# Target attention on eight cores: the scores of a group of eight pairs in one burst of matmuls

## The chip, the cores and the metric

The kernel runs on the 8 cores of one Trainium2 chip. Each core takes an eighth of the users (128 of 1024), and the cores do not exchange anything. The time is that of the slowest core, in microseconds (us) on the device. TensorE is called PE in the rows, VectorE DVE, ScalarE ACT, GpSimd POOL and SyncE SP; PEld is the loading of PE's weights.

## What is computed

For each user there are a query of 128 values, 200 keys of 128 values and a mask of 200 entries. A small network of three layers scores every key, a masked softmax turns the scores into weights, and the weighted keys are summed:

```python
q = query[:, None, :]
att_in = jnp.concatenate([qe, keys, qe - keys, qe * keys], axis=-1)   # qe: q broadcast over the keys
h = jax.nn.relu(att_in @ W1 + b1)          # 512 -> 256
h = jax.nn.relu(h @ W2 + b2)               # 256 -> 128
scores = (h @ W3 + b3)[..., 0]             # 128 -> 1
scores = jnp.where(mask_bool, scores, jnp.float32(-10000.0))
probs = jax.nn.softmax(scores, axis=-1) * mask_bool.astype(scores.dtype)
...
user_interest = jnp.einsum('bn,bnd->bd', probs, keys)
```

## The kernel before

A core works on 64 pairs of users; one pair has 2 x 200 = 400 columns (W). Pairs are gathered into nine groups, `GROUPS = (8, 8, 8, 8, 8, 8, 8, 4, 4)`, called g0 to g8 below. A softmax is taken over a whole group at once.

The order of the work is written out by hand. Every engine runs the same loop over steps t, and in a step it does the pieces that are due by a table of lags. PE in step t does layer 1 of pair t-2 (L719: two halves of W1 by two users, 4 matmuls, which are 8 in the trace, since each 4-byte matmul shows as two), then layer 2 of pair t-5 (L741: 6 matmuls of 400 columns from a high and a low part of layer 1's output), then scores if any are due. ACT in step t does the exponentials of a group if due (L475), the copy to the high part of pair t-3 (`high1`, L452), the relu of layer 1 of pair t-2 (L443, 4 instructions) and, from pair 16 on, the relu of layer 2 of pair t-5 (`hidden_layer2`, L458). DVE in step t makes the weights of layer 1 for pair t (L539), hides masked scores and finds the top if a group is due (L581, L587), does the relu of layer 2 for pairs below 16 (L565), the masked exponentials (`sums`, L597), the weighted sum of keys of an earlier pair (`pool_keys`, L623) and the low part of pair t-3 (`low1`, L556). The engines meet only at semaphores, so each may run ahead of the others as far as the buffers allow: three of layer 1's weights, two each of the two layers' PSUM banks.

The scores: the four quadrants of 32 rows of one PSUM bank hold the scores of four pairs. `score(pair)` at L745 issues 4 matmuls of 128x32 weights on 400 columns, one to each quadrant; they run side by side. The weights are a window of 32 columns in `w3_window`, zero but for one column, and the window's place selects the row of the quadrant that is written; a group of eight has two rows, and the second row's matmuls add to the first's. `SCORE_STEP` makes it due at every fourth pair, 7 steps after that pair (6 from g5 on). So a group of eight gets its first row four steps ahead of its second: 16 bursts of four matmuls (8 in the trace) in all. The last one (pair 63) stands behind the loop.

The layer 2 outputs wait in `hidden2`, which has `HIDDEN2_BUFS = 8` buffers; the relu that fills one waits on `scores_done` for the burst that read the old content. The exponentials of a group have two buffers in `exps`. When a group's masked exponentials are ready, SP writes them to DRAM and reads them back spread over the partitions (L352, L363), for DVE's `pool_keys`; for the last seven pairs of g6 POOL and ACT do that work (L405, L466), and for g7 and g8 PE spreads them (L782).

## Time and profile before

| | us |
|---|---|
| Median of 3 runs | 197.33 (197.31 to 197.88) |
| The profiled execution | 197.07 |
| Its span on the slowest core (core 7) | 195.3 |
| Spans of the eight cores | 191.6 to 195.3 |
| PE busy | 184.7 (95%) |
| DVE busy | 176.1 (90%) |
| ACT busy | 170.2 (87%) |

The span runs from the first to the last instruction of the core; 1.8 us of the execution lie around it. A matmul's time in the trace includes the time in which its results drain, and overlaps the next one; what a matmul costs PE is read from the distance between starts.

### The profile page before, as it was taken

The page shows a single profiled execution, that of the slowest core. Times are in us where ns is not written, and L with a number is a line of the kernel's source. Part 1 is how long each engine was busy: PE and PEld are TensorE (multiplying, and loading weights), DVE is VectorE, ACT ScalarE, POOL GpSimd, SP SyncE. Part 2 cuts the span into 40 slices and gives each one's busy share as a digit, 9 for nine tenths or more (in the row PEclk, how much of TensorE's full clock was granted, in tenths as well). Part 3 has the DMA queues.
Part 4 walks back from the last instruction along what each step waited for, and adds up shares of the span by engine and source line. Part 5 has one row for each costly group of instructions (what it writes and reads, how often), then busy time and mean ns, then how long its engine had stood idle before and what let it go on. Part 6 is the DMA issues. An engine that isn't in the chain of part 4 may idle for free.

```text
span 195.3 us, 3695 instructions; the slowest of 8 cores (191.6 to 195.3 us)
## 1 busy us (share of the span) xinstructions
PE 184.7 (95%) x1077; PEld 165.9 (85%) x1077; DVE 176.1 (90%) x536; ACT 170.2 (87%) x433; POOL 7.8 (4%) x12
## 2 busy tenths in 40 slices
PE   7499999999999999999999999999999999999960
PEld 7389998989898998989898989988998989898430
DVE  0479998999989999899999999999999999988785
ACT  3159997979789899989999899989998999898575
POOL 2000000000000000000000000000000000000173
PEclk9879999999999999999999999999999999999997
DMA  6899999997370005700170028200760075002740
GB/s 134 231 284 299 333 330 343 337 328 232 69 273 4 0 6 76 264 0 5 44 291 5 7 27 201 117 3 3 88 254 3 3 138 204 0 0 30 178 149 3
DMA packets 7892, 25.86 MB, mean 132 GB/s; under 512 B 1480, under 2 KB 2240, under 8 KB 7872
## 3 DMA queue, kind: packets, MB, share of 16 engines
q1 hardware_dynamic: 7728, 25.41, 44.6%
q10 hardware_dynamic: 144, 0.20, 0.6%
q8 instruction: 9, 0.15, 0.3%
q14 instruction: 11, 0.09, 0.1%
HBM read 25.46 MB, written 0.16 MB: 131 GB/s over the span
## 4 chain that ended last, share of the span: by engine, by line
PE 82%; DMA 8%; POOL 2%; ACT 2%; issue 2%; DVE 1%; SPq 1%; POOLq 0%; ACTq 0%; DVEq 0%
PE layer_ps L719 44%; PE layer_ps L741 32%; PE score_ps L759 6%; DMA spread<-kept_dram 4%; DMA first_sb<-first 4%; POOL spread L405 2%; ACT hidden L443 1%; PE layer_ps L705 1%; DMA kept_dram<-kept 1%; POOLq L149 0%; SPq L352 0%; ACT spread L466 0%; DVE kept L597 0%; DVE spread L623 0%; ACT exps L475 0%
## 5 line engine op out<-in xcount | busy, mean ns | idle before, releaser
L443 ACT ACTIVATE hidden<-layer_ps,biases 128x200 f32<-128x200 f32 x256 | 92.5, 494 | 10.4 <-PE layer_ps L719 10.3
L719 PE MATMUL layer_ps<-keys,user_weights 128*128 128x200 f32 x512 | 99.6, 339 | 0.3 <-ACT hidden L443 0.3
L719 PEld LDWEIGHTS layer_ps<-keys,user_weights 128*128 128x128 f32 x512 | 88.7, 192 | 10.0 <-issue 6.7
L556 DVE TENSOR_TENSOR hidden_low<-hidden,hidden_high 128x800 fp32r<-128x800 f32 x62 | 61.3, 988 | 1.0 <-ACT hidden_high L452 0.8
L452 ACT CAST hidden_high<-hidden 128x800 fp32r<-128x800 f32 x61 | 57.7, 946 | 0.6
L539 DVE SCALAR_TENSOR_TENSOR user_weights<-first_sb,key_weights 128x256 f32<-128x256 f32 x128 | 56.0, 480 | 0.8 <-PE layer_ps L719 0.8
L741 PE MATMUL layer_ps<-hidden_high,w_high 128*128 128x400 f32 x124 | 51.5, 416 | 0.0
L741 PE MATMUL layer_ps<-hidden_low,w_high 128*128 128x400 f32 x124 | 42.8, 345 | 0.0
L741 PE MATMUL layer_ps<-hidden_high,w_low 128*128 128x400 f32 x124 | 42.7, 344 | 0.0
L458 ACT ACTIVATE hidden<-layer_ps,second_sb 128x400 f32<-128x400 f32 x48 | 33.5, 697 | 1.5 <-PE layer_ps L741 1.5
L623 DVE SCALAR_TENSOR_TENSOR spread<-keys,spread 128x200 f32<-128x200 f32 x98 | 31.7, 363 | 0.8 <-DMA spread<-kept_dram 0.8
L741 PEld LDWEIGHTS layer_ps<-hidden_high,w_high 128*128 128x128 f32 x124 | 23.4, 189 | 0.7 <-issue 0.7
L741 PEld LDWEIGHTS layer_ps<-hidden_high,w_low 128*128 128x128 f32 x124 | 23.4, 189 | 0.0
L741 PEld LDWEIGHTS layer_ps<-hidden_low,w_high 128*128 128x128 f32 x124 | 23.3, 188 | 0.0
L759 PE MATMUL score_ps<-hidden,w_window 128*32 128x400 f32 x128 | 14.1, 511 | 0.0
L405 POOL TENSOR_TENSOR spread<-spread,keys 128x400 f32<-128x400 f32 x7 | 6.5, 955 | 183.9 <-DVE spread L623 182.8
L565 DVE TENSOR_SCALAR hidden<-layer_ps,second_sb 128x400 f32<-128x400 f32 x16 | 10.1, 633 | 1.9 <-PE layer_ps L741 1.1
L597 DVE SCALAR_TENSOR_TENSOR kept<-mask_int,exps 128x200 f32<-128x200 int32 x18 | 6.4, 384 | 2.9 <-ACT exps L475 2.8
L623 DVE DVE_READ_ACCUMULATOR spread<-keys,spread 128x1 f32 x98 | 8.3, 84 | 0.0
L475 ACT ACTIVATE exps<-score_ps,minus_top 128x200 f32<-128x200 f32 x18 | 7.7, 444 | 0.0
L466 ACT ACTIVATE spread<-spread 128x200 f32<-128x200 f32 x14 | 5.0, 362 | 2.7 <-POOL spread L405 2.7
L759 PEld LDWEIGHTS score_ps<-hidden,w_window 128*32 128x32 f32 x128 | 2.5, 108 | 4.6 <-issue 4.6
(45 smaller groups left out, 63.6 us busy)
## 6 DMA issues: line engine op xcount, KB each, us to landing
keys<-keys_t SPq DMA_DIRECT2D x15, 800.0 KB, 17.4
spread<-kept_dram SPq DMA_DIRECT2D x28, 402.0 KB, 7.5
keys<-keys_t SPq DMA_DIRECT2D x3, 200.0 KB, 7.7
first_sb<-first SPq DMA_DIRECT2D x1, 576.0 KB, 6.9
mask_int<-mask SPq DMA_DIRECT2D x28, 3.1 KB
kept_dram<-kept SPq DMA_DIRECT2D x28, 3.1 KB
keys<-keys_t ACTq DMA_DIRECT2D x1, 200.0 KB, 7.1
second_sb<-second SPq DMA_DIRECT2D x1, 129.5 KB, 7.3
```

The costliest lines, as they stand in the source:

```text
L405: nc.gpsimd.tensor_tensor(spread_of(pair), spread_of(pair), keys[:, pair], ALU.mult).then_inc(products_done, 1)
L443: last = nc.scalar.activation(hidden1[:, b, h, users(s)], layer1_ps[:, ps, h, users(s)], ACT.Relu, bias=biases[:, h, user:user + 1])
L452: nc.scalar.copy(hidden1_high[:, b], hidden1[:, pair % HIDDEN1_BUFS]).then_inc(high1_by_act, 1)
L458: nc.scalar.activation(hidden2[:, pair % HIDDEN2_BUFS], layer2_ps[:, pair % LAYER2_BUFS, 0:W], ACT.Relu, bias=b2_sb[:, 0:1]).then_inc(hidd ...
L475: nc.scalar.activation(exps[:, g % 2, s], score_ps[:, g % SCORE_BUFS, users(s)], ACT.Exp, bias=minus_top[:, g % 2, s:s + 1], accum_out=exp ...
L539: last = nc.vector.scalar_tensor_tensor(out=user_weights[:, b, s], in0=w1_prod, scalar=queries[:, user:user + 1], in1=key_weights[:], op0= ...
L556: nc.vector.tensor_tensor(hidden1_low[:, b], hidden1[:, pair % HIDDEN1_BUFS], hidden1_high[:, b].bitcast(F32), ALU.subtract).then_inc(low1 ...
L565: nc.vector.tensor_scalar(hidden2[:, b], layer2_ps[:, pair % LAYER2_BUFS, 0:W], b2_sb[:, 0:1], 0.0, ALU.add, ALU.max).then_inc(hidden2_by_ ...
L623: last = nc.vector.scalar_tensor_tensor(out=weights_of_keys[:, users(s)], in0=keys[:, pair, users(s)], scalar=1.0, in1=weights_of_keys[:, ...
L719: last = nc.tensor.matmul(layer1_ps[:, ps, h, users(s)], user_weights[:, b, s, h * P:(h + 1) * P], keys[:, pair, users(s)], start=True, st ...
L741: last = nc.tensor.matmul(layer2_ps[:, ps, 0:W], w[:, h], x[:, h], start=(n == 0), stop=(n == len(parts) - 1))
L759: last = nc.tensor.matmul(score_ps[QUADRANT * q:QUADRANT * (q + 1), g % SCORE_BUFS, 0:W], w3_window[:, MOST_ROWS - 1 - row:MOST_ROWS - 1 - ...
```

## The change

The score matmuls of a group are issued together, when its last pair is due: in g0 to g6 the four of the first row move four steps later, ahead of the four of the second row, and the `scores_done` semaphore counts groups in place of fours of pairs. Groups g7 and g8 have one row each and stay as they are. Layer 2's output gets twelve buffers in place of eight, since eight pairs must now be kept until the burst; the waits on `scores_done` are written for groups. To pay for them the exponentials get one buffer in place of two, with a new wait of ACT on `kept_done` of the group before.

```diff
-HIDDEN2_BUFS = 8
+HIDDEN2_BUFS = 12
+EXPS_BUFS = 1
...
-    SCORE_STEP = {p: p + (LAG_SCORE if GROUP_OF[p] < FIRST_HURRIED else LAG_SCORE_HURRIED)
-                  for p in range(QUADRANTS - 1, N_PAIRS - 1, QUADRANTS)}
+    SCORE_STEP = {g: GROUP_LAST[g] + (LAG_SCORE if g < FIRST_HURRIED else LAG_SCORE_HURRIED)
+                  for g in range(N_GROUPS - 1)}
...
-                act.wait_ge(scores_done, (pair - HIDDEN2_BUFS) // QUADRANTS + 1)
+                act.wait_ge(scores_done, GROUP_OF[pair - HIDDEN2_BUFS] + 1)
...
                 wait(act, denominator_done, g - 1)
+                wait(act, kept_done, g - EXPS_BUFS + 1)
                 for s in range(2):
-                    nc.scalar.activation(exps[:, g % 2, s], score_ps[:, g % SCORE_BUFS, users(s)], ACT.Exp,
+                    nc.scalar.activation(exps[:, g % EXPS_BUFS, s], score_ps[:, g % SCORE_BUFS, users(s)], ACT.Exp,
...
-                    dve.wait_ge(scores_done, (pair - HIDDEN2_BUFS) // QUADRANTS + 1)
+                    dve.wait_ge(scores_done, GROUP_OF[pair - HIDDEN2_BUFS] + 1)
...
-                dve.wait_ge(scores_done, (GROUP_LAST[g] + 1) // QUADRANTS)
+                dve.wait_ge(scores_done, g + 1)
...
-            def score(pair):
-
-                g = GROUP_OF[pair]
-                row = (pair - GROUP_START[g]) // QUADRANTS
-                if row == 0:
-
-                    wait(pe, exps_done, 2 * (g - SCORE_BUFS + 1))
-                if pair == QUADRANTS - 1:
+            def score(g):
+
+                wait(pe, exps_done, 2 * (g - SCORE_BUFS + 1))
+                if g == 0:
 
                     pe.wait_ge(w3_loaded, 16)
 
-                wait_hidden2(pe, pair)
-                for q in range(QUADRANTS):
-                    b = (pair - QUADRANTS + 1 + q) % HIDDEN2_BUFS
-                    last = nc.tensor.matmul(score_ps[QUADRANT * q:QUADRANT * (q + 1), g % SCORE_BUFS, 0:W],
-                                            w3_window[:, MOST_ROWS - 1 - row:MOST_ROWS - 1 - row + QUADRANT],
-                                            hidden2[:, b],
-                                            start=(row == 0), stop=(row == GROUPS[g] // QUADRANTS - 1))
+                wait_hidden2(pe, GROUP_LAST[g])
+                rows = GROUPS[g] // QUADRANTS
+                for row in range(rows):
+                    for q in range(QUADRANTS):
+                        b = (GROUP_START[g] + row * QUADRANTS + q) % HIDDEN2_BUFS
+                        last = nc.tensor.matmul(score_ps[QUADRANT * q:QUADRANT * (q + 1), g % SCORE_BUFS, 0:W],
+                                                w3_window[:, MOST_ROWS - 1 - row:MOST_ROWS - 1 - row + QUADRANT],
+                                                hidden2[:, b], start=(row == 0), stop=(row == rows - 1))
                 last.then_inc(scores_done, 1)
```

How the order moves, in the program's own listing. On PE, after layer 2 of pair 5, before:

```order
L741 MATMUL layer2_ps<-hidden1_low,w2_high 128x400
L759 MATMUL score_ps<-hidden2,w3_window 32x400 [waits hidden2_by_dve,w3_loaded]
L759 MATMUL score_ps<-hidden2,w3_window 32x400 x3
L719 MATMUL layer1_ps<-keys,user_weights 128x200 [waits hidden1_done,weights_ready]
L719 MATMUL layer1_ps<-keys,user_weights 128x200 x3
```

And after layer 2 of pair 9, four pairs later, before:

```order
L741 MATMUL layer2_ps<-hidden1_low,w2_high 128x400
L759 MATMUL score_ps<-hidden2,w3_window 32x400 [waits hidden2_by_dve]
L759 MATMUL score_ps<-hidden2,w3_window 32x400 x3
L719 MATMUL layer1_ps<-keys,user_weights 128x200 [waits hidden1_done,weights_ready]
```

At the second of these places in the changed kernel (at the first, layer 1 of pair 9 follows layer 2 of pair 5 directly):

```order
L743 MATMUL layer2_ps<-hidden1_low,w2_high 128x400
L759 MATMUL score_ps<-hidden2,w3_window 32x400 [waits hidden2_by_dve,w3_loaded]
L759 MATMUL score_ps<-hidden2,w3_window 32x400 x7
L721 MATMUL layer1_ps<-keys,user_weights 128x200 [waits hidden1_done,weights_ready]
```

Four matmuls have moved from the first place to the second, and PE changes from 128-column weights to 32-column ones and back once where it did so twice. On ACT, at the exponentials of g2, before:

```order
L475 ACTIVATE exps,exp_sum<-score_ps,minus_top 128x200 [waits denominator_done,minus_top_done]
L475 ACTIVATE exps,exp_sum<-score_ps,minus_top 128x200
```

and in the changed kernel:

```order
L477 ACTIVATE exps,exp_sum<-score_ps,minus_top 128x200 [waits kept_done,denominator_done,minus_top_done]
L477 ACTIVATE exps,exp_sum<-score_ps,minus_top 128x200
```

Only the wait is new; the place of the exponentials among ACT's instructions is the same.

## Rows read from the trace of the kernel before

**Rows 1.** The page: its head, the chain that ended last, layer 1's matmuls, the scores' weight loads.

```profile
span 195.3 us, 3695 instructions; the slowest of 8 cores (191.6 to 195.3 us)
...
PE 82%; DMA 8%; POOL 2%; ACT 2%; issue 2%; DVE 1%; SPq 1%; POOLq 0%; ACTq 0%; DVEq 0%
...
L719 PE MATMUL layer_ps<-keys,user_weights 128*128 128x200 f32 x512 | 99.6, 339 | 0.3 <-ACT hidden L443 0.3
...
L759 PEld LDWEIGHTS score_ps<-hidden,w_window 128*32 128x32 f32 x128 | 2.5, 108 | 4.6 <-issue 4.6
```

**Rows 2.** Timeline of PE over four steps: start us, length us, engine, line, operation.

```profile
41.49 1.62 PE L719 MATMUL layer_ps<-keys,user_weights 128*128 128x200 f32 x8
...
44.05 1.51 PE L719 MATMUL layer_ps<-keys,user_weights 128*128 128x200 f32 x8
...
46.49 1.52 PE L719 MATMUL layer_ps<-keys,user_weights 128*128 128x200 f32 x8
...
51.21 0.35 PE L741 MATMUL layer_ps<-hidden_low,w_high 128*128 128x400 f32 x1
51.48 0.88 PE L759 MATMUL score_ps<-hidden,w_window 128*32 128x400 f32 x8
52.29 1.62 PE L719 MATMUL layer_ps<-keys,user_weights 128*128 128x200 f32 x8
```

**Rows 3.** Timeline inside that burst: its weight loads, first and second four matmuls.

```profile
51.48 0.16 PEld L759 LDWEIGHTS score_ps<-hidden,w_window 128*32 128x32 f32 x8 [0.27 <-issue]
51.48 0.54 PE L759 MATMUL score_ps<-hidden,w_window 128*32 128x400 f32 x4
...
51.84 0.52 PE L759 MATMUL score_ps<-hidden,w_window 128*32 128x400 f32 x4
```

**Rows 4.** Timeline of ACT: the relu of layer 1, pairs 37, 38, 39.

```profile
107.95 1.38 ACT L443 ACTIVATE hidden<-layer_ps,biases 128x200 f32<-128x200 f32 x4 [0.53 <-PE layer_ps L719]
...
111.24 1.43 ACT L443 ACTIVATE hidden<-layer_ps,biases 128x200 f32<-128x200 f32 x4
...
113.72 1.47 ACT L443 ACTIVATE hidden<-layer_ps,biases 128x200 f32<-128x200 f32 x4
```

**Rows 5.** Timeline before g6's last burst: relu of layer 2, pair 55; the burst.

```profile
165.72 0.79 ACT L458 ACTIVATE hidden<-layer_ps,second_sb 128x400 f32<-128x400 f32 x1
...
167.83 0.88 PE L759 MATMUL score_ps<-hidden,w_window 128*32 128x400 f32 x8
```

**Rows 6.** Timeline: relu of layer 2 of pair 14; low part and layer 2 of pair 17.

```profile
55.05 0.63 DVE L565 TENSOR_SCALAR hidden<-layer_ps,second_sb 128x400 f32<-128x400 f32 x1 [0.58 <-PE layer_ps L741]
...
58.89 0.98 DVE L556 TENSOR_TENSOR hidden_low<-hidden,hidden_high 128x800 fp32r<-128x800 f32 x1
...
60.95 0.48 PE L741 MATMUL layer_ps<-hidden_high,w_high 128*128 128x400 f32 x1
```

**Rows 7.** Timeline: g4's first spread weights used, low part and layer 2, pair 49.

```profile
142.72 0.37 DVE L623 SCALAR_TENSOR_TENSOR spread<-keys,spread 128x200 f32<-128x200 f32 x1
...
143.30 0.99 DVE L556 TENSOR_TENSOR hidden_low<-hidden,hidden_high 128x800 fp32r<-128x800 f32 x1
...
148.36 0.48 PE L741 MATMUL layer_ps<-hidden_high,w_high 128*128 128x400 f32 x1
```

**Rows 8.** Timeline of DVE: g6's masked exponentials.

```profile
173.59 0.37 DVE L597 SCALAR_TENSOR_TENSOR kept<-mask_int,exps 128x200 f32<-128x200 int32 x1 [0.81 <-ACT exps L475]
```

**Rows 9.** The chain that ended last, two pieces of it: start us, length us, what.

```profile
167.90 0.81 PE score_ps L759 x8
...
172.97 0.52 ACT exps L475 x2
```

**Rows 10.** PE by windows: stretch, its length, busy (instructions), granted clock, DMA, GB/s.

```profile
8.00:12.00 4.00, 3.95 (x17) 0.57 1.07 315
51.40:52.30 0.90, 0.90 (x10) 1.00 0.65 68
184.40:191.00 6.60, 4.58 (x37) 1.00 0.44 167
```

More of the change, by code:

```diff
@@ L189, in target_attention_kernel @@
         masked = sb("masked", [P, MASKED_BUFS, W])
-        exps = sb("exps", [P, 2, 2, N_KEYS])
+        exps = sb("exps", [P, EXPS_BUFS, 2, N_KEYS])
         kept = sb("kept", [P, 2, ROW])
@@ L598, in sums @@
                         out=kept[:, g % 2, users(s)], in0=mask_int[:, g % MASK_BUFS, users(s)], scalar=0.0,
-                        in1=exps[:, g % 2, s], op0=ALU.is_gt, op1=ALU.mult, accum_out=kept_sum[:, s:s + 1])
+                        in1=exps[:, g % EXPS_BUFS, s], op0=ALU.is_gt, op1=ALU.mult, accum_out=kept_sum[:, s:s + 1])
                 last.then_inc(kept_done, 1)
@@ L804, in _ @@
                     layer2(pair)
-                for pair in due(SCORE_STEP, t):
-                    score(pair)
+                for g in due(SCORE_STEP, t):
+                    score(g)
             for pair in range(FIRST_PAIR_BY_PE, GROUP_START[-1]):
                 spread_by_pe(pair)
-            score(N_PAIRS - 1)
+            score(N_GROUPS - 1)
             for _ in range(WARM_SPREAD):
```

## The prediction, made before the changed kernel ran

> **What bounds the kernel now.** I read the page first. The chain that ended last is 82% PE, and PE's largest group, layer 1, had 0.3 us of idle time before its 512 matmuls [rows 1]. Then the timeline of PE: between 17.6 and 180 us the view of waits has no line for PE at all, and every step has the same length. So up to the last pairs the kernel is as long as PE's program. The end of the chain shows what hangs on it: the last burst of g6 at 167.90, then layer 1 of pair 60, ACT's exponentials of g6 at 172.97 [rows 9], the DMA that spreads them, the products of POOL and ACT, and DVE's last product. Nothing in that tail runs on a clock of its own; it starts when PE has come so far. A microsecond taken from PE before 167.9 is a microsecond off the end, as long as ACT and DVE keep up.
>
> **What a burst costs.** A step without scores takes 46.49 - 44.05 = 2.44 us from layer 1 to layer 1 (2.445 as a mean over many). Four steps with one burst take 52.29 - 41.49 = 10.80 us [rows 2]. 10.80 - 4 x 2.445 = 1.02 us per burst. Inside the burst the first four matmuls start at 51.48 and the second four at 51.84 [rows 3]: one pass over the 400 columns takes 0.36 us, and a burst is two passes (the two halves of a 4-byte matmul), 0.72 us. The other 0.30 us is the change to 32-column weights and back, and the rows show where it sits: the burst starts 0.27 us after the last matmul of layer 2 where its neighbours inside layer 2 stand 0.18 apart (0.09 more); layer 1 starts 0.45 after the second pass in place of 0.36 (0.09 more); and the first step behind the burst takes 44.05 - 41.49 = 2.56 us, 0.12 more than the others, because the second load of layer 1's weights was not ready [rows 2].
>
> **What the change removes.** Seven groups (g0 to g6) have two rows and now get one burst. The passes stay: two per row, four per group. What goes is one entry and exit per group: 7 x 0.30 = 2.1 us. A joined burst should take 4 x 0.36 + 0.30 = 1.74 us where two took 2.04. That a third pass follows the second at 0.36 us is not shown in this trace; the nearest row is the second behind the first, which also loads new weights into the same four quadrants and also adds to what the pass before it wrote. I take 0.36. The bounds are: 0.34 us, the distance from the last start of the first four to the first start of the second four (the four starts are 0.02 us apart: 0.54 us for all four, 0.52 for one [rows 3]), which for seven new row changes gives 7 x 0.02 = 0.15 us more gain; and the 0.45 us of the burst's end in place of 0.36, 7 x 0.09 = 0.6 us less.
>
> **Whether ACT keeps up.** With the first burst gone PE runs seven steps of 2.445 us in a row. ACT's own step is 113.72 - 111.24 = 2.48 us, and the step with exponentials takes 111.24 - 107.95 = 3.29 us [rows 4]. For a group that is 7 x 2.48 + 3.29 = 20.65 us, against PE's 8 x 2.445 + 1.74 = 21.30 us afterwards (21.60 before). So ACT still has 0.65 us to spare in a group, but it is late in between: 0.84 us after the exponentials, growing by 0.035 us per step, up to 1.1 us just before the burst, where before the middle burst let it catch up (it waited 0.53 us for PE at 107.95). Layer 1 of PE needs the relu of two pairs before; it has 1.95 us in hand when ACT is on time, so 0.85 us stay. The tightest place is new: from g5 on the burst comes six steps after its last pair and needs that pair's relu of layer 2. Before, that ended at 165.72 + 0.79 = 166.51 and the burst started at 167.83 [rows 5], 1.3 us in hand; with ACT 0.95 us later, 0.35 us stay for g6 and about 0.5 for g5. No wait, but little room.
>
> **Whether DVE keeps up.** The place with the least room is pair 17: its low part ends at 58.89 + 0.98 = 59.87, and layer 2 takes it at 60.95 [rows 6], 1.08 us in hand. There PE will be one middle burst and one saving earlier, 1.02 + 0.30 = 1.32 us. If DVE came at its old time, PE would wait 0.24 us, once. But DVE itself stood waiting for PE in this stretch: 0.58 us before the relu of pair 14 [rows 6], and shorter ones before pairs 6, 7, 9, 11 and 15. All of these move with PE. Followed instruction by instruction, DVE comes to pair 17's low part about 1.2 us earlier, and 0.9 us stay. I book 0; the bounds are 0 and 0.24. The four relus of pairs 8 to 11 also lose their wait on `scores_done`, at which nobody had waited.
>
> Later a new wait of DVE appears. From a group's exponentials to the first use of its spread weights PE's program had four steps and a middle burst; now four steps. DVE already came to g4's first use at 142.72 [rows 7] no later than the DMA had landed; now it comes up to 1.0 us too early. Behind that wait stand pair 49's low part and the weights of pair 53. The low part ends at 143.30 + 0.99 = 144.29 and layer 2 takes it at 148.36 [rows 7]: 4.1 us in hand, of which PE takes back 1.8. The wait is hidden. So is a second one: a joined burst ends 0.7 us later against its neighbours, and DVE's search for the top may have to wait up to 0.45 us for it. At the end DVE has 0.81 us of idle time in front of g6's masked exponentials [rows 8], which hang on ACT, and ACT at that point hangs on layer 1 of pair 60 [rows 9], behind the last burst. So the tail moves by the whole amount.
>
> **The single buffer of exponentials** costs nothing: the top of a group, on which ACT waits already, is found by DVE behind the masked exponentials of the group before, so the new wait on `kept_done` is over by then. Queued behind it on ACT are the copy and relus that PE needs, so it would be dear if I am wrong; but DVE's own order excludes that. Twelve buffers for layer 2's output release a buffer three steps ahead of its use (pair 20 needs g1's burst in step 22, its relu is in step 25); before, it was two steps or more.
>
> **Sum.** On the profiled execution: 197.07 - 2.1 = 194.97 us. The median of the runs is 0.26 above that execution, so 195.2 us, 1.1% less than 197.33.
>
> **The rivals.**
> *The second row's loads are exposed.* All eight loads of a burst stood between 51.48 and 51.64, the second four while the first four matmuls were streaming [rows 3]; so loads do run beside matmuls of the same four quadrants. If the third pass's loads could not, each row change would cost a load of 0.11 us [rows 1] plus 0.02 us of spacing, and 7 x 0.13 = 0.9 us would be given back: 196.1 us. The Trainium skill, "TensorE: Matmul & The Clock Gate", section "Part 3: Packing small matmuls — row/col tiling", states that a weight load overlaps matmuls in flight only when its row group differs; the four quadrants here share all rows, so by that rule the rival would hold. By the same rule the second pass's loads would have waited too, and the trace does not agree for them. I give it 0.08.
> *ACT's delay reaches PE.* For: the room before the bursts of g5 and g6 shrinks to 0.35 and 0.5 us, and ACT's durations are known to me from one execution. A further delay of 0.3 to 0.5 us per group would hold PE at those bursts, and DVE's wait for the DMA could add to it: 0.4 to 1.1 us in all, 195.6 to 196.3 us. Against: ACT's starts repeat to 0.02 us from group to group. 0.14.
> *No gain.* The tail hangs on something that does not move, such as the spreading DMA; the time stays within 0.3%. 0.04.
> *Slower: the clock falls.* The granted clock fell once, in the stretch 8 to 12 us, to a mean of 0.57 [rows 10]: about (1 - 0.57) x 4 / 0.5 = 3.4 us at the lower level of 1.2 GHz, after a start in which PE had stood still for half of the time. If a burst of 1.7 us with narrow weights counted as rest, each such fall would cost about 1.7 us, and from the second on the change loses: 195.2 + 2 x 1.7 = 198.6 us, more with more. Against it: the clock stayed at its full 2.4 GHz through a burst, and from 184.40 to 191.00 with PE busy only 4.58 of 6.60 us [rows 10]. 0.06, which holds also other ways to end above 198.
>
> **How the numbers follow.** The forecast has 0.68; the first two rivals 0.22, both faster than before; no gain 0.04; slower 0.06. About 0.3% (0.6 us) is what a measurement of this kernel can tell from no change. Faster by more: 0.68 + 0.22 = 0.90, less 0.01 for the far end of ACT's delay: 0.89. Within: 0.05. Slower: 0.06. The forecast's own spread is 195.05 (row changes at 0.34 us) to 195.8 (at 0.45 us); the 0.26 us between the profiled execution and the median is of the same size as the spread of the runs, and without it the low end is 194.8. The range 194.7 to 196.2 takes in these, the first rival and most of the second, and leaves out some 0.12.
>
> **What would show it.** In the timeline after, a joined burst of 16 matmuls, four starts of four each at distances of 0.36 us; layer 1 to layer 1 across it 2.445 + 1.74, with the part behind; eight steps in 21.30 us; still no line for PE in the view of waits up to the last pairs; the last burst of g6 at about 165.8 and its exponentials at about 170.9. Wrong would be: a distance of 0.45 us or more between the second and third four (first rival), a wait of PE for the relu of ACT before a burst (second), a granted clock below 1.00 between 12 and 190 us (the last), or a tail that starts 2.1 us earlier and does not end so.

## The result, and the profile after

The changed kernel takes 195.46 us (median of 4 runs, 195.28 to 196.00) where the kernel before, on the same chip, took 197.54 us (4 runs, 197.31 to 197.88). The ratio is 0.990, with a 95% interval of 0.988 to 0.992: about 2.0 us faster (2.1 us between the medians), against 2.1 us forecast. The spans of the cores in the profiled execution run from 189.1 to 193.7 us (191.6 to 195.3 before).

The page of the changed kernel: its head, the chain that ended last, the largest group and the two groups of the scores, against [rows 1]:

```profile
span 193.7 us, 3687 instructions; the slowest of 8 cores (189.1 to 193.7 us)
...
PE 88%; DMA 4%; POOL 3%; ACT 1%; DVE 1%; issue 1%; POOLq 0%; ACTq 0%; DVEq 0%
...
L721 PE MATMUL layer_ps<-keys,user_weights 128*128 128x200 f32 x512 | 99.6, 339 | 0.2 <-ACT hidden L444 0.2
...
L759 PE MATMUL score_ps<-hidden,w_window 128*32 128x400 f32 x128 | 12.6, 506 | 0.0
...
L759 PEld LDWEIGHTS score_ps<-hidden,w_window 128*32 128x32 f32 x128 | 3.2, 109 | 5.6 <-issue 5.6
```

Layer 1 still waited for nothing that matters (0.2 us), and PE's share of the chain is 88%: the kernel is still as long as PE's program. That the share grew from 82% comes from the end of the chain, which runs over other links here (below), and not from the bursts. The count of score matmuls is unchanged (128).

The timeline of PE over a joined burst (start us, length us, engine, line, operation), against [rows 2]:

```profile
38.49 1.51 PE L721 MATMUL layer_ps<-keys,user_weights 128*128 128x200 f32 x8
...
40.75 0.35 PE L743 MATMUL layer_ps<-hidden_low,w_high 128*128 128x400 f32 x1
41.02 1.55 PE L759 MATMUL score_ps<-hidden,w_window 128*32 128x400 f32 x16
42.51 1.62 PE L721 MATMUL layer_ps<-keys,user_weights 128*128 128x200 f32 x8
...
45.06 1.18 PE L721 MATMUL layer_ps<-keys,user_weights 128*128 128x200 f32 x6
```

From layer 1 to layer 1 across the burst it is 42.51 - 38.49 = 4.02 us, and the step behind it takes 45.06 - 42.51 = 2.55 us. Two plain steps take 2 x 2.445, so the joined burst costs 6.57 - 4.89 = 1.68 us (1.70 from whole groups: layer 1 of pair 37 to that of pair 45 takes 21.26 us, less 8 x 2.445). The forecast was 1.74. Its first matmul starts 0.27 us after the last of layer 2, exactly as a single burst did [rows 2].

Its weight loads, in the timeline of the loads, against [rows 3]:

```profile
41.02 0.16 PEld L759 LDWEIGHTS score_ps<-hidden,w_window 128*32 128x32 f32 x8 [0.27 <-issue]
41.39 0.13 PEld L759 LDWEIGHTS score_ps<-hidden,w_window 128*32 128x32 f32 x4 [0.21 <-issue]
41.72 0.13 PEld L759 LDWEIGHTS score_ps<-hidden,w_window 128*32 128x32 f32 x4 [0.21 <-issue]
```

A pass is the run of four matmuls over the four quadrants. The four passes start at 41.025, 41.385, 41.721 and 42.057. The loads of the third pass stand at 41.39, one pass ahead of their use and beside the matmuls of the second. So the distances are 0.360, 0.336 and 0.336 us: the first distance, on which the forecast rested, is the long one.

The places where room was left. ACT around the exponentials, against [rows 4]:

```profile
107.94 1.39 ACT L444 ACTIVATE hidden<-layer_ps,biases 128x200 f32<-128x200 f32 x4 [0.16 <-PE layer_ps L721]
...
111.24 1.44 ACT L444 ACTIVATE hidden<-layer_ps,biases 128x200 f32<-128x200 f32 x4
...
113.72 1.49 ACT L444 ACTIVATE hidden<-layer_ps,biases 128x200 f32<-128x200 f32 x4
```

The steps are 3.30 and 2.48 us as before; ACT's wait for PE in front of them shrank from 0.53 to 0.16 us. Its relu of layer 1 starts 0.89, 0.93, 0.97, 1.00, 1.02, 1.06 and 1.09 us after PE has finished the pair, in the seven steps behind the exponentials, and 0.04 us after it again behind the burst. The tightest place, the burst of g6, against [rows 5]:

```profile
164.97 0.88 ACT L459 ACTIVATE hidden<-layer_ps,second_sb 128x400 f32<-128x400 f32 x1
...
166.13 1.22 PE L759 MATMUL score_ps<-hidden,w_window 128*32 128x400 f32 x12
```

The relu of pair 55 ends at 165.85, and the burst starts at 166.13: 0.28 us in hand where 0.35 were forecast (0.35 for g5, forecast 0.5). DVE and PE at pair 17, against [rows 6]:

```profile
59.01 0.99 DVE L558 TENSOR_TENSOR hidden_low<-hidden,hidden_high 128x800 fp32r<-128x800 f32 x1
...
60.95 0.48 PE L743 MATMUL layer_ps<-hidden_high,w_high 128*128 128x400 f32 x1
```

Here 60.95 - 60.00 = 0.95 us are in hand (forecast 0.9). Against [rows 7], the first use of g4's spread weights and the low part behind it:

```profile
142.32 0.36 DVE L625 SCALAR_TENSOR_TENSOR spread<-keys,spread 128x200 f32<-128x200 f32 x1
...
142.89 0.98 DVE L558 TENSOR_TENSOR hidden_low<-hidden,hidden_high 128x800 fp32r<-128x800 f32 x1
```

No wait for the spreading DMA is seen, here or at the other groups, on any of the eight cores; in the kernel before, DVE had waited for it on four of them, by 0.2 to 0.8 us in all. g6's masked exponentials, against [rows 8]:

```profile
172.57 0.37 DVE L599 SCALAR_TENSOR_TENSOR kept<-mask_int,exps 128x200 f32<-128x200 int32 x1 [0.45 <-ACT exps L477]
```

It waits for ACT as before, for less long. The end of the chain of waits, against [rows 9]:

```profile
166.21 1.48 PE score_ps L759 x16
...
177.67 0.81 PE score_ps L759 x8
...
180.30 0.52 ACT exps L477 x2
...
183.27 3.74 POOL spread L406 x4
```

These are not the links of [rows 9]. There the chain left PE behind g6's last burst and went over g6's exponentials and the DMA that spreads them. Here it stays on PE up to g7's burst at 177.67, and goes on over g7's exponentials, DVE and POOL; no spreading DMA is in it. The traces of all cores show that this is the usual end: seven of eight cores have it in the kernel before, and seven of eight in the changed one. Core 7 of the kernel before, from which the rows were read, was the exception. Its chain has

```profile
177.89 7.71 DMA spread<-kept_dram
```

and its tail from pair 60 on was 26.64 us long where the others had 26.09 to 26.12.

PE by windows, against [rows 10], and the view of PE's waits:

```profile
12.00:160.00 148.00, 147.78 (x880) 1.00 0.48 146
```

```profile
PE layer_ps L707 <- DMA first_sb<-first: 3.1, 1, 3.1
PE layer_ps L700 <- DVE hidden L505: 1.1, 1, 1.1
PE layer_ps L781 <- DVE kept L599: 1.0, 1, 1.0
PE layer_ps L790 <- DVE pooled L640: 0.4, 1, 0.4
PE layer_ps L721 <- ACT hidden L444: 0.2, 1, 0.2
```

The granted clock stayed at 1.00, the level of 2.4 GHz, from 12 to 160 us, joined bursts included. PE's waits are those of the start (L707, L700, L721) and of the last pairs (L781, L790); none is at a burst.

**Where the time went, by stretches.** The starts of layer 1 divide the span into stretches (us; core 1 in both). From pair 21 to pair 60 all cores agree within 0.01 us; from pair 1 to pair 21 they differ by up to 0.8 us within one execution.

| stretch | before | after |
|---|---|---|
| pair 1 to pair 21 | 51.21 | 50.52 |
| pair 21 to pair 60 | 105.55 | 103.85 |
| pair 60 to the end of the span | 26.11 | 26.12 |
| pair 1 to pair 60 | 156.76 | 154.37 |

PE's program became 2.39 us shorter on this core, and the tail moved with it wholly. Four groups (pair 21 to 53) take 85.14 us in place of 86.50 on every core, 0.34 us less per group, and 7 x 0.34 = 2.4. The two profiled executions compare less well as wholes: the slowest core of after reached pair 1 at 12.48 us, that of before at 11.88, which takes 0.6 us from the gain, and the longer tail of the latter adds 0.5 us to it.

**Outside the span.** The profiled execution took 196.00 us with a longest span of 193.7: 2.3 us lie outside the span, where it was 1.8 before. That was not in the forecast, and the experiments return to it.

### The profile page after: what moved, and what is told of

It reads as the page before. It is cut to its first block, busy times and chain, and to the rows that moved or that the text cites. A ratio compares the mean times of both kernels' runs of the same rounds, so it can differ in the third digit from the quotient of the medians.

```text
span 193.7 us, 3687 instructions; the slowest of 8 cores (189.1 to 193.7 us)
## 1 busy us (share of the span) xinstructions
PE 183.5 (95%) x1077; PEld 168.5 (87%) x1077; DVE 175.3 (90%) x536; ACT 170.7 (88%) x433; POOL 7.8 (4%) x12
## 4 chain that ended last, share of the span: by engine, by line
PE 88%; DMA 4%; POOL 3%; ACT 1%; DVE 1%; issue 1%; POOLq 0%; ACTq 0%; DVEq 0%
PE layer_ps L721 46%; PE layer_ps L743 35%; PE score_ps L759 6%; DMA first_sb<-first 4%; POOL spread L406 3%; PE layer_ps L707 1%; ACT hidden L444 1%; DVE spread L625 1%; POOLq L150 0%; ACT spread L467 0%; DVE kept L599 0%; ACT exps L477 0%; DVE pooled L640 0%; DVE kept L613 0%; ACTq L150 0%
## 5 line engine op out<-in xcount | busy, mean ns | idle before, releaser
L444 ACT ACTIVATE hidden<-layer_ps,biases 128x200 f32<-128x200 f32 x256 | 94.7, 526 | 8.1 <-PE layer_ps L721 7.8
L721 PE MATMUL layer_ps<-keys,user_weights 128*128 128x200 f32 x512 | 99.6, 339 | 0.2 <-ACT hidden L444 0.2
L721 PEld LDWEIGHTS layer_ps<-keys,user_weights 128*128 128x128 f32 x512 | 90.1, 193 | 5.1 <-issue 4.4
L453 ACT CAST hidden_high<-hidden 128x800 fp32r<-128x800 f32 x61 | 59.8, 980 | 0.6
L459 ACT ACTIVATE hidden<-layer_ps,second_sb 128x400 f32<-128x400 f32 x48 | 35.6, 742 | 1.5 <-PE layer_ps L743 1.5
L759 PE MATMUL score_ps<-hidden,w_window 128*32 128x400 f32 x128 | 12.6, 506 | 0.0
L759 PEld LDWEIGHTS score_ps<-hidden,w_window 128*32 128x32 f32 x128 | 3.2, 109 | 5.6 <-issue 5.6
L431 ACT ACTIVATE biases<-layer_ps,second_sb 128x128 f32<-128x128 f32 x2 | 0.6, 366 | 7.5 <-PE layer_ps L707 7.5
```

The costliest lines, as they stand in the source:

```text
L444: last = nc.scalar.activation(hidden1[:, b, h, users(s)], layer1_ps[:, ps, h, users(s)], ACT.Relu, bias=biases[:, h, user:user + 1])
L453: nc.scalar.copy(hidden1_high[:, b], hidden1[:, pair % HIDDEN1_BUFS]).then_inc(high1_by_act, 1)
L459: nc.scalar.activation(hidden2[:, pair % HIDDEN2_BUFS], layer2_ps[:, pair % LAYER2_BUFS, 0:W], ACT.Relu, bias=b2_sb[:, 0:1]).then_inc(hidd ...
L721: last = nc.tensor.matmul(layer1_ps[:, ps, h, users(s)], user_weights[:, b, s, h * P:(h + 1) * P], keys[:, pair, users(s)], start=True, st ...
L759: last = nc.tensor.matmul(score_ps[QUADRANT * q:QUADRANT * (q + 1), g % SCORE_BUFS, 0:W], w3_window[:, MOST_ROWS - 1 - row:MOST_ROWS - 1 - ...
```

## The experiments

All are compared with the kernel before on the same chip and in the same rounds. "PE, 21 to 53" is the distance between the starts of layer 1 of these two pairs. "Outside" is an execution's time less its longest span.

**1. The buffers alone.** The kernel before with the changed buffers and ACT's new wait; the scores are still issued in fours.

```diff
-HIDDEN2_BUFS = 8
+HIDDEN2_BUFS = 12
+EXPS_BUFS = 1
...
                 wait(act, denominator_done, g - 1)
+                wait(act, kept_done, g - EXPS_BUFS + 1)
```

> The kernel before with only the buffers of the change: twelve buffers of layer 2's output, one of exponentials with the wait on kept_done; the scores stay in sixteen bursts of one row. Theory (the gain is the seven entries and exits of a burst on PE): no change, 197.5 us, ratio 1.000 within 0.002. Rival (part of the gain comes from buffers that come free earlier, or the single buffer costs something): 195.5 to 196.5 us, or above 198.

Measured: 197.38 us against 197.16, ratio 1.0009 (0.9995 to 1.0024); PE, 21 to 53: 86.50 us, as before. The single buffer of exponentials costs nothing and the twelve buffers bring nothing. All of the change's effect comes from the place of the matmuls.

**2. Two bursts in the same late step.** The changed kernel, but the first row's matmuls stand between layer 1 and layer 2 of the step in which the second row's stand behind layer 2. Everything is as late as in the changed kernel, but the entry to 32-column weights and the exit from them are paid twice again.

```diff
             for t in range(STEPS):
                 for pair in pairs_at(t, LAG_LAYER1):
                     layer1(pair)
+                for g in due(SCORE_STEP, t):
+                    if GROUPS[g] > QUADRANTS:
+                        score(g, range(0, 1))
                 for pair in pairs_at(t, LAG_LAYER2):
                     layer2(pair)
                 for g in due(SCORE_STEP, t):
-                    score(g)
+                    score(g, range(1, 2) if GROUPS[g] > QUADRANTS else None)
```

> The changed kernel, but the two rows of a group of eight are two bursts again, both in the late step: the first between layer 1 and layer 2, the second behind layer 2. Passes, buffers and steps are those of the changed kernel, only the seven additional entries and exits are back. Theory: they cost 7 x 0.34 = 2.4 us again, 197.5 to 197.9 us, ratio 0.999 to 1.002. Rival (the gain comes from where the first row stands, with seven undisturbed steps in a row): the gain stays, 195.5 us, ratio 0.990.

Measured: 197.07 us, ratio 0.9992 (0.9975 to 1.0008); PE, 21 to 53: 86.5 us. The timeline of PE on core 1 shows both bursts:

```profile
80.83 1.51 PE L721 MATMUL layer_ps<-keys,user_weights 128*128 128x200 f32 x8
82.28 0.88 PE L761 MATMUL score_ps<-hidden,w_window 128*32 128x400 f32 x8
83.08 0.45 PE L743 MATMUL layer_ps<-hidden_high,w_high 128*128 128x400 f32 x1
...
84.37 0.88 PE L761 MATMUL score_ps<-hidden,w_window 128*32 128x400 f32 x8
85.18 1.11 PE L721 MATMUL layer_ps<-keys,user_weights 128*128 128x200 f32 x5
```

The gain is gone entirely. So it does not come from the later place of the first row, from ACT or DVE being given a longer run, or from the waits that now count groups; it comes from the bursts being one.

**3. The entry alone, added.** The changed kernel with seven further bursts at the old places of the first rows. Each has four matmuls of 32-column weights on only 16 columns, which write a part of the bank that nobody reads.

```diff
+            def tiny(g):
+                if g == 0:
+                    pe.wait_ge(w3_loaded, 16)
+                for q in range(QUADRANTS):
+                    nc.tensor.matmul(score_ps[QUADRANT * q:QUADRANT * (q + 1), g % SCORE_BUFS, W:W + TINY],
+                                     w3_window[:, MOST_ROWS - 1:MOST_ROWS - 1 + QUADRANT],
+                                     hidden2[:, GROUP_START[g] % HIDDEN2_BUFS, 0:TINY], start=True, stop=True)
```

> The changed kernel with seven additional bursts of four matmuls on only 16 columns, at the places where the first rows stood; they write columns of the score bank that nobody reads. They carry no work worth speaking of, so they price the entry and exit alone. Theory: 0.34 us and two very short passes each, 7 x 0.35 to 0.45 = 2.5 to 3.2 us over the changed kernel, 198.0 to 198.7 us, ratio 1.002 to 1.006. Rival (the cost lies in the length of a burst, the entry is hidden under the waits for data): under 0.1 us each, 195.5 to 196.2 us.

Measured: 197.66 us, ratio 1.0024 (1.0012 to 1.0036). PE, 21 to 53, takes 86.70 us where the changed kernel takes 85.14: 0.39 us for each added burst with almost no columns in it. The timeline of PE on core 5:

```profile
73.54 0.35 PE L744 MATMUL layer_ps<-hidden_low,w_high 128*128 128x400 f32 x1
73.81 0.25 PE L772 MATMUL score_ps<-hidden,w_window 128*32 128x16 f32 x8
74.00 1.62 PE L722 MATMUL layer_ps<-keys,user_weights 128*128 128x200 f32 x8
...
76.56 0.67 PE L722 MATMUL layer_ps<-keys,user_weights 128*128 128x200 f32 x3
```

The same three signs as at a full burst: 0.27 us ahead of the entry in place of 0.18, layer 1 again with a first load that begins only when layer 1 does (at 74.00) and not ahead of it, and a following step of 76.56 - 74.00 = 2.56 us. The sizes on PE are as expected, and the median of the longest spans is 195.8 us against 192.95 in experiment 4: 2.85 us more. The time stayed a little under the 198.0 to 198.7 us expected because this kernel has less time outside the span (1.75 to 1.92 us, against 1.94 to 2.47 in experiment 4).

**4. The changed kernel again.** No edit.

> The changed kernel as it is, beside the others on the same chip: ratio 0.990 as before, 195.5 us. In its profile a joined burst of 1.70 us against 1.02 for a single one.

Measured: 195.30 us (4 runs), ratio 0.9902 (0.9887 to 0.9916); PE, 21 to 53: 85.14 us.

**5. The same small bursts with 128-column weights.** If the price in experiment 3 is that of the change of width, four short matmuls without such a change should cost little.

```diff
-                    nc.tensor.matmul(score_ps[QUADRANT * q:QUADRANT * (q + 1), g % SCORE_BUFS, W:W + TINY],
-                                     w3_window[:, MOST_ROWS - 1:MOST_ROWS - 1 + QUADRANT],
-                                     hidden2[:, GROUP_START[g] % HIDDEN2_BUFS, 0:TINY], start=True, stop=True)
+                    nc.tensor.matmul(score_ps[:, g % SCORE_BUFS, W:W + TINY], hidden2[:, b, 0:P],
+                                     hidden2[:, b, 0:TINY], start=True, stop=True)
```

> As the run with the tiny bursts, but the seven additional bursts are four matmuls with 128-column weights over all quadrants, on 16 columns, one after the other. In the run before, a tiny burst with 32-column weights cost PE 0.39 us (86.70 - 85.14 us over four groups, divided by four). Theory (the price is the change of the weights' width): most of it goes; what stays is eight short matmuls behind each other, 8 x 0.02 to 0.06 us, and no late second load in layer 1, so 0.15 to 0.4 us in all but without the 0.11 us in the step behind. Rival (the price is any interruption of the run of wide matmuls by short ones of another shape, whatever their width): gaps of 0.27 us ahead and the slow step of 2.56 us behind stay as they are, 0.4 us or more.

Measured: 201.01 us against 197.13, ratio 1.0195 (1.0159 to 1.0232); PE, 21 to 53: 88.75 us, which is 0.90 us per burst. The expected size was badly wrong. The timeline of PE:

```profile
74.98 0.96 PE L771 MATMUL score_ps<-hidden 128*128 128x16 f32 x8
75.79 1.60 PE L722 MATMUL layer_ps<-keys,user_weights 128*128 128x200 f32 x8
...
78.33 0.84 PE L722 MATMUL layer_ps<-keys,user_weights 128*128 128x200 f32 x4
```

Eight matmuls (four instructions) on 16 columns stand 0.11 us apart, 0.81 us in all. The 16 columns don't explain that: in experiment 3 eight matmuls on 16 columns, side by side, took 0.25 us. What differs is a load of full weights ahead of each matmul, and that the matmuls don't run side by side. So this run doesn't isolate the change of width as it was meant to. One thing in it can still be read: the burst starts 0.19 us after the last matmul of layer 2 (74.79), the normal distance, where the narrow burst had 0.27. So the 0.09 us at the entry goes with the change of width. The step behind it is 2.54 us, long like the one behind a narrow burst, as the rival had it: that 0.1 us of the price comes without a change of width too. How much of the rest belongs to the width was not split further.

**6. All bursts one step earlier.** The room in front of the bursts was known by now (0.3 us at the least, with six steps); this moves g0 to g4 to six steps too, the same as g5 and g6.

```diff
-LAG_SCORE = 7
+LAG_SCORE = 6
```

> The changed kernel with the lag of the scores 6 for all groups in place of 7 for g0 to g4. The room of a burst before the relu of its last pair is then 0.3 to 0.4 us in all groups, as it is already in g5 (144.88 - 144.53) and g6 (166.14 - 165.85). Theory (0.3 us is enough, ACT's times repeat): no wait of PE, 195.3 us, ratio 0.990. Rival (the room is used up in some groups by ACT's delay): 0.1 to 0.5 us per group, 195.8 to 197.5 us.

Measured: 194.35 us, ratio 0.9868 (0.9840 to 0.9896). PE, 21 to 53, takes 85.04 us, but pair 9 to 21 takes 32.73 where it took 32.63: PE's program is as long as in the changed kernel. PE waits at no burst; on the slowest core 0.34 to 0.35 us are in hand ahead of the bursts of g2 to g6.

**7. The bursts of g5 and g6 one step earlier still.** How much room is there really?

```diff
-LAG_SCORE_HURRIED = 6
+LAG_SCORE_HURRIED = 5
```

> The changed kernel with the scores of g5, g6 and g7 five steps behind their last pair in place of six: the burst now stands right behind layer 2 of the very pair whose relu it needs. Theory (PE's room is 0.3 us of one step): PE waits 2.445 - 0.3 = 2.1 us in each of g5 and g6 and about as much in g7, 195.3 + 4 to 6 = 199.5 to 201.5 us. Rival (ACT would deliver earlier when asked, since it catches up while PE stands): under 1 us per group, below 198.5 us.

Measured: 202.6 us (2 runs), ratio 1.0285 (1.024 to 1.033). The view of PE's waits on core 1:

```profile
PE score_ps L759 <- issue: 6.5, 3, 2.2
```

PE waits at three bursts, 2.2 us each: the relu that it now waits for lies one step of 2.445 us later, less the 0.28 us that were in hand. That is the number read from the rows of after (2.445 - 0.28 = 2.17), and a second, independent sign that the room before those bursts is real and just as small as it looks. The expectation had three such waits too, but booked 4 to 6 us for them where they add up to 6.5; with 2.7 us outside the span the time came out above the 201.5 us expected at most.

**8 and 9. The changed kernel and the one of experiment 6, side by side.** The theory was that they are equally fast, since PE's program is equally long.

> The changed kernel, on the same chip as the next run, to compare the two lags of the scores: ratio 0.990, some 1% under the kernel before.

> The changed kernel with the scores of all groups six steps behind their last pair. In the run before it came out at 194.35 us against 195.3 us for the changed kernel on another chip, but its PE takes 85.04 us from layer 1 of pair 21 to that of pair 53 where the changed kernel takes 85.14, and has no wait less. Theory: PE's program is equally long, both are equal within 0.2%. Rival: it is really faster by 0.3 to 0.5%, and something outside PE's steady stretch gives it.

Measured: the changed kernel 195.55 us (0.9908, 0.9894 to 0.9922), the earlier one 194.63 us (0.9863, 0.9847 to 0.9879). The intervals are apart, so the theory fell. The longest spans differ by only 0.2 us in the median (193.05 and 192.85); the rest is outside the span: 2.43 to 3.16 us in the changed kernel, 1.75 to 1.82 us in the earlier one. In the same rounds the kernel before has a median longest span of 195.4 us and 1.76 to 2.03 us outside. So the change takes 2.35 us off the span and gives back 0.6 us outside it.

One thing in the traces goes with it. The queue that brings instructions moves nine packets of 16 KB per core. The last one starts at one of two moments: ahead of the core's last instruction, mostly by about 9 us (5 to 19), or after it. The row of the DMA queues counts it only in the first case; the changed kernel of experiment 8 and the earlier one of experiment 9 differ as the changed kernel and experiment 6 do:

```profile
q8 instruction: 8, 0.13, 0.3%
```

```profile
q8 instruction: 9, 0.15, 0.3%
```

(the first from the page of the changed kernel, the second from that of experiment 6). By kernel:

| kernel | start of the last packet, in the profiled run | outside, by run |
|---|---|---|
| experiments 2, 3, 5, 6, 9 | before the end on all cores | 1.74 to 1.92 |
| before, experiment 1 | 1.1 to 1.3 us behind the last instruction on 4 or 5 cores | 1.76 to 2.36 |
| changed (three labels), experiment 7 | 1.2 to 1.8 us behind the last instruction on 3 or 4 cores | 1.94 to 3.16 |

A late packet alone does not bring the extra: in the profiled execution of the kernel before it was late on four cores, and only 1.8 us lay outside the span.

**10 to 12. The instruction stream shifted.** If the extra hangs on where the stream of PE's instructions falls against its packets, more or fewer small matmuls at the start should move it. Those matmuls only keep PE busy until the first data have come.

```diff
-WARM_HEAD = 8
+WARM_HEAD = 12
```

Experiment 11 has 4 in place of 8; experiment 12 is experiment 6 with 12.

> The changed kernel with four more small matmuls (128 columns) that only keep PE busy at the start, while the first data are on their way; twelve in place of eight. What is asked is only the time outside the span. The runs so far: 1.75 to 1.92 us in most kernels, 1.9 to 3.2 us in the changed kernel, with a last 16 KB packet of the instruction queue behind the last instruction on many cores. Theory A (the extra hangs on where the instruction stream of this kernel falls against its packets): a shift of eight instructions on PE may take it away; the time outside the span then falls to about 1.8 us and the time to about 194.8 us. Theory B (the extra belongs to the changed order itself, as the end of its work): it stays at 2.4 to 2.8 us, and the time at 195.4 us. In both the span stays within 0.2 us of 193.0, and PE from pair 21 to 53 takes 85.14 us.

> The changed kernel with four small warming matmuls at the start in place of eight: the same shift of the instruction stream the other way. Theory A: the time outside the span differs from the 2.2 to 2.8 us of the changed kernel in at least one of the two shifted kernels. Theory B: it stays at 2.4 to 2.8 us in both. The span may get up to 1 us longer at the start if PE's clock comes later; from pair 21 to 53 PE takes 85.14 us.

> The version with all bursts one step earlier (six steps after a group's last pair), with twelve small warming matmuls at the start in place of eight. Without them it had 1.75 to 1.82 us outside the span and 194.5 us. Theory A: the shift can bring the extra here as well as take it away there; outside the span 1.8 or up to 2.8 us. Theory B (the earlier bursts are what is free of it): 1.8 us and 194.5 us again.

| | us | ratio (95%) | longest span | outside | start of the last packet |
|---|---|---|---|---|---|
| 10: changed, 12 small matmuls | 192.93 | 0.9786 (0.976 to 0.9813) | 191.0 to 191.9 | 1.80 to 1.89 | before the end, all cores |
| 11: changed, 4 small matmuls | 195.16 | 0.9891 (0.9873 to 0.9909) | 192.6 to 193.2 | 1.99 to 2.50 | 1.1 to 1.9 us behind the last instruction, 6 cores |
| 12: earlier, 12 small matmuls | 194.32 | 0.9833 (0.9787 to 0.9879) | 191.1 to 192.7 | 1.84 to 1.91 | before the end, all cores |

Two things came out. First, the extra outside the span is not a property of the joined bursts: eight more instructions in the same order take it away, as theory A had it, and the packet comes early again on all eight cores. Eight fewer (experiment 11) do not. The mechanism in between (what makes the packet late, and what then waits for it) was not tried and stays open. That the late packet and the extra go together is a loose correlation over fourteen profiled executions, not shown cause, and in experiment 10 the start of the kernel changed as well.

Second, and against both theories, the longest span of experiment 10 is 2.0 us shorter. That is all ahead of pair 21. Pair 21 to 53 takes 85.14 us as ever and pair 60 to the end 26.1 us, but the timeline of PE on core 0 has, in the changed kernel,

```profile
3.78 1.06 PE L700 MATMUL layer_ps<-hidden 128*128 128x128 f32 x4
7.44 1.16 PE L707 MATMUL layer_ps<-first_sb 128*128 128x128 f32 x8 [2.60 <-DMA first_sb<-first]
8.91 6.47 PE L721 MATMUL layer_ps<-keys,user_weights 128*128 128x200 f32 x25 [0.31 <-DVE user_weights L541]
```

and with twelve small matmuls, on the same core,

```profile
3.78 2.41 PE L700 MATMUL layer_ps<-hidden 128*128 128x128 f32 x12
7.25 1.16 PE L707 MATMUL layer_ps<-first_sb 128*128 128x128 f32 x8 [1.06 <-DMA first_sb<-first]
8.71 2.94 PE L721 MATMUL layer_ps<-keys,user_weights 128*128 128x200 f32 x16 [0.31 <-DVE user_weights L541]
```

PE stood still for 1.06 us ahead of the first data in place of 2.60, and the windows from 8 to 12 us on that core (stretch, length, busy, granted clock, DMA, GB/s), the changed kernel first, read

```profile
8.00:12.00 4.00, 3.69 (x15) 0.58 0.71 223
```

```profile
8.00:12.00 4.00, 3.42 (x21) 1.00 0.70 211
```

The clock stayed at 2.4 GHz where it had fallen to 1.2 GHz for much of that stretch. Pair 0's layer 1 takes 1.43 us in place of 2.80 on this core, and 1.36 to 1.43 us on all eight cores of experiment 10, where seven of the eight took 1.95 to 2.80 in the changed kernel. On most of those seven the record of the granted clock does not show it. Only cores 0 and 6 have less than 1.00 there; on core 5 it reads 1.00 from the start to 160 us, and yet

```profile
7.95 2.08 PE L707 MATMUL layer_ps<-first_sb 128*128 128x128 f32 x8 [3.11 <-DMA first_sb<-first]
```

the same eight matmuls that took 1.16 us on core 0 take 2.08, and pair 0's layer 1 takes 2.67. Whether the clock or something else slowed them is not shown. In experiment 12 the record falls on two cores all the same:

```profile
8.00:12.00 4.00, 4.00 (x18) 0.57 0.72 229
```

Pair 0 took 2.62 and 2.50 us on them, and they were the slowest, at 192.2 and 192.1 us; the one execution of that kernel with a longest span of 191.1 us took 193.0 us. So the difference between experiments 12 and 10 is the start again. No single number of small matmuls was shown to be safe, and the idle time ahead of the first data does not decide alone: PE had stood still for 1.9 us on these two cores, but core 1 of experiment 8 was slow (2.08 us for the eight matmuls of L707) after 0.66 us, and core 3 of experiment 10 was not after 1.58. By the median, experiment 10 is the fastest kernel of the study: 2.1% faster than the kernel before, of which the change itself gives half.

## Why the prediction was right, and where it missed

**What bounds the kernel** held: PE has no wait from 17.6 to 175 us on any core, and the tail (26.11 and 26.12 us from pair 60 on core 1) moved by the whole amount. The links of the tail, though, were read from the one core where the spreading DMA was in the chain. On the other seven, and on the slowest core of the changed kernel, the chain stays on PE up to g7's burst. This changes no term of the sum, as both ways start from PE, but it made the rival of the unmoved DMA look nearer than it was.

**The price of an entry and exit** was the right mechanism with a size too small. Experiment 2 shows that the gain belongs to the joining alone, and experiment 3 that the price can be added back almost without the columns. That it is the change of width and nothing else is not shown: experiment 5 supports it for the 0.09 us at the entry, and finds the slow step behind without any change of width. The step that failed is the split of a burst: one pass over the 400 columns 0.36 us, and "The other 0.30 us is the change to 32-column weights and back". The 0.36 us were read from the first pass of a burst, which is 0.024 us longer than the ones behind it; a bare pass is 0.336. So a single burst of 1.02 us has 0.67 us of passes and about 0.34 us of entry and exit, and a joined one is 4 x 0.336 + 0.34 = 1.69 us (measured 1.70). The bound at 0.34 us went the right way and was given too few places: it was charged to the seven new row changes alone (0.15 us), when both passes that a joined burst has more than a single one were mis-sized. PE's program gave 2.39 us, not 2.1.

**The sum** still came out at 195.46 for 195.2 because a second miss went the other way: "1.8 us of the execution lie around it" was carried over as a constant, and it became 2.2 to 2.8 in these runs. The first miss makes the kernel 0.3 us faster than forecast, the second about 0.6 us slower. That the total came so close is in part luck.

**The exposed loads** did not come: third and fourth pass follow at 0.336 us, with their loads a pass ahead. The Trainium skill, "TensorE: Matmul & The Clock Gate", section "Part 3: Packing small matmuls — row/col tiling", has loads overlap matmuls in flight only for another row group. Here four quadrants share all rows, and the trace does not agree. The same section also lets a load be pulled ahead when it targets the background weight buffer; whether that is what happened no run here shows.

**ACT's delay** grew as worked out (0.89 to 1.09 us, forecast 0.84 to 1.1) and left 0.28 us in hand at the tightest burst; one step earlier (experiment 7) PE waits 2.2 us at each of three bursts. **DVE** kept 0.95 us at pair 17 (0.9). The step "Later a new wait of DVE appears" failed: DVE waits for the spreading DMA nowhere. It had no term in the sum, since it was forecast as hidden. **The single buffer** costs nothing (experiment 1). **The clock** stayed at 1.00 through the joined bursts, so the slower rival fell; where PE does run slowly is the start, whose order of work the change leaves as it was.

## What to carry to other kernels

Where PE is the bound, count how often it changes between full-width and quadrant weights, and join the narrow bursts: read the price from a whole stretch of steps with and without a burst, not from the distance of its first two matmuls. Check the engine that gets its break taken away, at the step before the burst, where it is latest. Compare spans by stretches between fixed points of the program before comparing totals, and look at how PE's clock comes through the first data's arrival: here four more small matmuls took 2.0 us off the longest span of the changed kernel, nearly as much as the change itself (2.35), though only 0.1 to 0.4 us off that of experiment 6's kernel. Before a tail is explained by the chain of one core, look at the chains of the others.

## What the runs showed of the hardware that was not expected

- A burst of 128x32 weights between matmuls of 128x128 weights costs 0.34 us of PE beside its passes, with two passes or four (0.39 us for a whole burst on 16 columns). The Trainium skill, "TensorEngine Tiling (Array Packing)", section "Key Properties", says that changing the tiling mode drains TensorE. The trace shows a longer distance at the change, 0.27 us in place of 0.18, which fits; a full drain it does not show, as the burst starts at 41.02 and the matmul ahead of it is recorded up to 40.75 + 0.35 = 41.10. About 0.1 us of the price lies in the step behind the burst (2.55 us in place of 2.445), and a burst of full-width weights brings it too (2.54 us, experiment 5).
- Matmuls with full weights on only 16 columns stand 0.11 us apart, so four short instructions cost 0.8 us: more than the two passes of a single burst over 400 columns (0.67 us).
- An idle stretch of PE of 2.6 us at the start was followed by a granted clock of 0.58 in the stretch from 8 to 12 us, and one of 1.06 us by 1.00 (core 0 of the changed kernel and of experiment 10). Over all cores the length of the idle stretch does not decide it.
- Matmuls can take nearly double their time while the record of the granted clock reads 1.00: eight matmuls in 2.08 us in place of 1.16 (core 5 of the changed kernel).
- The part of an execution outside the longest span is not constant between kernels: 1.74 to 3.16 us. All runs above 2.0 us belong to kernels in whose profiled execution a last 16 KB instruction packet starts 1.1 to 1.9 us after the last instruction on some cores; such a packet was there without the extra too. The cause is open.
